# Two PSUM banks in turn for the side jobs of a streamed attention

## What was changed

The side jobs of the stream take banks 7 and 5 in turn, save in the slots where token 0's products need bank 5, where all go to bank 7. A job waits for the job that last used its bank (and, in bank 5, for the reader of token 0's products). Token 0's products wait for the last job in bank 5. Jobs that so far relied on an earlier bank wait get the wait for their input written out. All readers of bank 7 now read the bank of their job.

```diff
+def bank_shared(slot):
+    return slot not in FIRST_VALUES and not any(first_key_slot(g) <= slot <= post_slot(g) for g in range(GROUPS))
+
+def job_banks():
+    banks_, last = [], 7
+    for i, job in enumerate(JOBS):
+        if i >= FIRST_JOBS:
+            last = 5 if last == 7 and bank_shared(job[0]) and job[0] < STREAM else 7
+            banks_.append(last)
+        else:
+            banks_.append(i)
+    return banks_
+
+JOB_BANKS = job_banks()
+
 def job_bank(i):
-    return i if i < FIRST_JOBS else 7
+    return JOB_BANKS[i]
+
+def bank_of(kind, n, c):
+    return job_bank(job_of(kind, n, c)) * BANK
+
+def previous_in_bank(i):
+    return next((k for k in range(i - 1, FIRST_JOBS - 1, -1) if job_bank(k) == job_bank(i)), FIRST_JOBS - 1)
+
+def last_in_bank(bank, slot):
+    return max((k for k in range(FIRST_JOBS, len(JOBS)) if job_bank(k) == bank and JOBS[k][0] <= slot), default=None)
+
+def first_keys_through(i):
+    return sum(first_key_slot(g) < JOBS[i][0] for g in range(GROUPS))
...
                 def wait_bank(i):
-                    before = i - 1
+                    before = previous_in_bank(i)
+                    if job_bank(i) == 5 and first_keys_through(i):
+                        pe_.wait_ge(first_added, first_keys_through(i))
+                    if job_bank(i) == 5 and before < FIRST_JOBS:
+                        pe_.wait_ge(fuse_sb, 4)
+                        return
+                    if job_bank(i) == 5:
+                        pe_.wait_ge(first_value_sb, sum(v <= JOBS[i][0] for v in FIRST_VALUES))
+                    wait_job(before)
+
+                def wait_job(before):
                     kind, c = JOBS[before][2], JOBS[before][4]
...
                         for j in range(3):
-                            at = 7 * BANK + j * D
+                            at = job_bank(i) * BANK + j * D
                             last = nc.tensor.transpose(ps[0:T, at:at + D], oT[:, c % 2, T * j:T * (j + 1)], ident[:])
...
                     if kind == "s":
+                        pe_.wait_ge(tokens_sb, NC + c // 6 + 1)
                         return similarities(c)
                     if kind == "d":
+                        pe_.wait_ge(tokens_sb, NC + c + 1)
                         return look_hidden(c)
...
+                    if (kind, n) in (("v", H0), ("k", 4), ("q", 3 * NC + NC)):
+                        pe_.wait_ge(tokens_sb, NC)
...
                 def first_values(n):
                     pe_.wait_ge(first_token_ready, n + 1)
                     if n == 1:
                         pe_.wait_ge(first_added, NC)
+                    wait_job(last_in_bank(5, FIRST_VALUES[n]))
...
                 def first_keys_T(g):
...
                     if g >= 1:
                         pe_.wait_ge(first_added, g)
+                    wait_job(last_in_bank(5, first_key_slot(g)))
```

More of the change, by code:

```diff
@@ L291, in moved_through, with similarity_bank @@
     return 16 * sum(moves_of(k) for k in range(i + 1) if is_pair(JOBS[k]) and (n - pairs_before(k)) % STAGED == 0)
-def job_bank(i):
-    return i if i < FIRST_JOBS else 7
+def bank_shared(slot):
[10 more added lines that the diff above has]
+JOB_BANKS = job_banks()
+def job_bank(i):
+    return JOB_BANKS[i]
+def bank_of(kind, n, c):
+    return job_bank(job_of(kind, n, c)) * BANK
+def similarity_bank(n):
+    return job_bank(job_of("s", 0, n)) * BANK if any(job[2:] == ("s", 0, n) for job in JOBS) else 7 * BANK
+def previous_in_bank(i):
[4 more added lines that the diff above has]
+    return sum(first_key_slot(g) < JOBS[i][0] for g in range(GROUPS))
 def vit_kernel(nc, x, cls_tok, W, Wq, Wk, Wv, Wo, bo, gamma, beta, W_q, keys, down, up, qkv,
@@ L861, in sims_out @@
                     act.wait_ge(top_ready, n - 1)
-                copy(sims[:, n % 2, :], ps[0:T, 7 * BANK:8 * BANK]).then_inc(sim_sb, 1)
+                copy(sims[:, n % 2, :], ps[0:T, similarity_bank(n):similarity_bank(n) + BANK]).then_inc(sim_sb, 1)
             def look_exp(n):
@@ L872, in look_hidden @@
                 tiles = hexp[:, g // NC, 3 * (g % NC):3 * (g % NC) + 3, :]
-                copy(tiles.rearrange("p t c -> p (t c)"),
-                     ps[0:T, 7 * BANK:7 * BANK + 3 * NCAND]).then_inc(hidden_sb, 1)
+                first = bank_of("d", 0, g) if g < GROUPS_IN else 7 * BANK
+                copy(tiles.rearrange("p t c -> p (t c)"), ps[0:T, first:first + 3 * NCAND]).then_inc(hidden_sb, 1)
             def look_tokens(g):
@@ L879, in look_tokens @@
                 c = g % NC
-                copy(xnT_look[:, CH * c:CH * (c + 1)], ps[:, 7 * BANK:7 * BANK + CH]).then_inc(tokens_sb, 1)
+                first = bank_of("x", 0, g) if g < GROUPS - 1 else 7 * BANK
+                copy(xnT_look[:, CH * c:CH * (c + 1)], ps[:, first:first + CH]).then_inc(tokens_sb, 1)
             def gelu(n):
@@ L901, in values_out @@
                     for j in range(3):
-                        last = nc.scalar.activation(value_sb[:, j, :], ps[0:T, 7 * BANK + j * D:7 * BANK + (j + 1) * D],
+                        first = bank_of("o", 0, cc) + j * D
+                        last = nc.scalar.activation(value_sb[:, j, :], ps[0:T, first:first + D],
                                                     ACT.Copy, scale=rrec[:, at + j:at + j + 1])
@@ L908, in high_part @@
                     _, _, kind, n, c = JOBS[i]
+                    at = job_bank(i) * BANK
                     if kind == "o":
@@ L922, in high_part @@
                         act.wait_ge(tokens_ps, c + 1)
-                        copy(xnT_peer[:, CH * c:CH * (c + 1)], ps[:, 7 * BANK:7 * BANK + CH]).then_inc(tokens_sb, 1)
+                        copy(xnT_peer[:, CH * c:CH * (c + 1)], ps[:, at:at + CH]).then_inc(tokens_sb, 1)
                         return
@@ L931, in high_part @@
                         copy(xnT[0:NCAND, CH * c:CH * (c + 1)],
-                             ps[0:NCAND, 7 * BANK:7 * BANK + CH]).then_inc(own_wexpT_sb, 1)
+                             ps[0:NCAND, at:at + CH]).then_inc(own_wexpT_sb, 1)
                         return
@@ L937, in high_part @@
                         act.wait_ge(xnT_ps[2], c + 1)
-                        copy(xnT[:, CH * c:CH * (c + 1)], ps[:, 7 * BANK:7 * BANK + CH]).then_inc(xnT_ready[2], 1)
+                        copy(xnT[:, CH * c:CH * (c + 1)], ps[:, at:at + CH]).then_inc(xnT_ready[2], 1)
                         return
@@ L944, in high_part @@
                                w_sim[:, 0:BANK], w_sim[:, BANK:2 * BANK])[c]
-                        copy(dst, ps[:, 7 * BANK:7 * BANK + dst.shape[1]]).then_inc(setup_sb, 1)
+                        copy(dst, ps[:, at:at + dst.shape[1]]).then_inc(setup_sb, 1)
                         return
@@ L1236, in own_step @@
                     dve.wait_ge(own_eout_ps, c + 1)
-                    nc.vector.tensor_tensor(tiles, ps[0:T, 7 * BANK:7 * BANK + 3 * D], tiles,
+                    nc.vector.tensor_tensor(tiles, ps[0:T, bank_of("u", 0, c):bank_of("u", 0, c) + 3 * D], tiles,
                                             ALU.add).then_inc(own_added, 1)
@@ L1359, in stream @@
                         for j in range(3):
+                            first = bank_of("o", 0, cc) + j * D
                             last = nc.vector.scalar_tensor_tensor(
-                                y[:, 3 * c + j, :], ps[0:T, 7 * BANK + j * D:7 * BANK + (j + 1) * D],
+                                y[:, 3 * c + j, :], ps[0:T, first:first + D],
                                 rrec[:, at + j:at + j + 1], y[:, 3 * c + j, :], ALU.mult, ALU.add)
@@ L1726, in look_weights @@
                     pe_.wait_ge(setup_sb, 4)
-                first = 7 * BANK
+                first = bank_of("w", 0, c)
                 if c < 2:
@@ L1785, in similarities @@
                 t, side = n // 2 % NT, n % 2
-                mm(ps[0:T, 7 * BANK:8 * BANK], xnT_look[:, T * t:T * (t + 1)],
+                mm(ps[0:T, similarity_bank(n):similarity_bank(n) + BANK], xnT_look[:, T * t:T * (t + 1)],
                    w_sim[:, side * BANK:(side + 1) * BANK]).then_inc(sim_ps, 1)
@@ L1845, in own_job @@
                     tiles = range(3 * c, 3 * c + 3)
-                    first = 7 * BANK
+                    first = bank_of(kind, 0, c)
                     if kind == "e":
@@ L1893, in job @@
                         for j in range(3):
-                            last = nc.tensor.transpose(ps[:, 7 * BANK + T * j:7 * BANK + T * (j + 1)],
+                            at = job_bank(i) * BANK + T * j
+                            last = nc.tensor.transpose(ps[:, at:at + T],
                                                        xn[:, 3 * c + j, :], ident[0:T, 0:T])
@@ L2030, in look_hidden @@
                     t = 3 * (g % NC) + j
-                    at = 7 * BANK + j * NCAND
+                    at = (bank_of("d", 0, g) if g < GROUPS_IN else 7 * BANK) + j * NCAND
                     last = mm(ps[0:T, at:at + NCAND], xnT_look[:, T * t:T * (t + 1)], w_down[:])
```

(3 more changed lines are left out.)

## The program it belongs to

```python
h = cls_token ++ (x @ W + pe)                      # (8, 1025, 128)
h = h + L0_attn(layernorm(h))                      # 8 heads, K=64, V=128
h = h + L0_ffn(layernorm(h))                       # product-key experts
h = h + L1_attn(layernorm(h))
h = h + L1_ffn(layernorm(h))

def L0_attn(x):
    q, k, v = x @ Wq, x @ Wk, x @ Wv
    scores = einsum('bqhk,bshk->hbqs', q, k) / 8
    scores = where(scores == 0, -1e9, scores)
    o = einsum('hbqs,bshd->bqhd', softmax(scores), v) @ Wo + bo
    y = o + x
    return (y - mu) * rsqrt(var + 1e-6) * gamma + beta

def L0_ffn(x):
    q = x @ W_q                                    # 2 x 8 heads x 64
    sim = einsum('pbnhd,hkpd->pbnhk', q, keys)     # 64 keys on each side
    # top 16 of each side, top 16 of their sums, gelu(x . w_down), softmax, sum of w_up
```

## Where the time went without the edit

| | before |
|---|---|
| median of three runs | 1099.82 us (1098.42 to 1100.45) |
| the profiled execution | 1101.11 us, span 1099.2 us |
| TensorE matmul busy | 908.9 us, 83% of the span, x5130 |
| VectorE busy | 827.5 us, 75% |
| ScalarE busy | 683.7 us, 62% |
| GpSimd busy | 201.2 us, 18% |
| granted TensorE clock, mean of the slowest core | 0.921 |

### One profiled run, no edit

One profiled execution on the slowest core, in us unless ns is written; L12 is line 12 of the kernel. 1 busy time (PEld: TensorE's weight loads), 2 busy tenths in 40 slices (PEclk: granted clock), 3 DMA queues, 4 the chain that ended last, 5 costly groups with the idle time before them and its releaser, 6 DMA issues. The chain is left out here.

```text
span 1099.2 us, 16831 instructions; the slowest of 8 cores (1093.7 to 1099.2 us)
## 1 busy us (share of the span) xinstructions
PE 908.9 (83%) x5130; PEld 671.5 (61%) x5130; DVE 827.5 (75%) x3404; ACT 683.7 (62%) x1114; POOL 201.2 (18%) x296
## 2 busy tenths in 40 slices
PE   2689999999988999899879997883668447899896
PEld 2468877877767767676667775651436324555554
DVE  1356556677997979987999899958996569777761
ACT  0278878899878878788869875842223122454453
POOL 0000000003213232323413331331564000000000
PEclk9889999999999999999999998996778668899997
DMA  4332111111122121111111111000000100000000
GB/s 115 80 90 65 39 27 28 31 46 26 40 65 65 37 54 27 26 27 26 27 27 27 27 26 26 1 1 1 1 1 5 22 4 1 1 1 1 1 8 13
DMA packets 40696, 31.21 MB, mean 28 GB/s; under 512 B 16579, under 2 KB 40222, under 8 KB 40606
## 3 DMA queue, kind: packets, MB, share of 16 engines
q1 hardware_dynamic: 39302, 29.02, 11.8%
q10 hardware_dynamic: 1304, 1.11, 0.4%
HBM read 4.36 MB, written 0.52 MB: 4 GB/s over the span
## 5 line engine op out<-in xcount | busy, mean ns | idle before, releaser
L1719 PE MATMUL ps<-pt_whole,v_all 128*128 128x342 f32 x768 | 250.4, 459 | 0.0
L835 ACT ACTIVATE rings<-ps 114x1026 f32<-114x1026 f32 (+1 forms) x146 | 150.0, 1027 | 60.3 <-PE ps L1719 36.3
L1374 DVE CUSTOM_DVE_ANT_0 rings<-rings 114x1025 f32<-114x1025 f32 x144 | 183.0, 1271 | 5.0
L975 ACT ACTIVATE rings<-rings,rowmax 114x1025 f32<-114x1025 f32 x144 | 166.4, 1156 | 24.6 <-DVE rowmax L1374 24.5
L1719 PEld LDWEIGHTS ps<-pt_whole,v_all 128*128 128x128 f32 x768 | 143.8, 195 | 57.2 <-issue 4.2
L835 ACT ACTIVATE pt_whole<-ps 128x912 f32<-128x912 f32 x144 | 134.2, 932 | 39.9 <-PE ps L1999 39.9
L1999 PEld LDWEIGHTS ps<-ident,rings 114*128 114x128 f32 x1152 | 124.7, 140 | 39.3 <-ACT rings L975 3.3
L1999 PE MATMUL ps<-ident,rings 114*128 114x114 f32 x1152 | 136.1, 261 | 2.4 <-ACT pt_whole L835 2.3
L1082 ACT ACTIVATE big<-ps 114x684 f32<-114x684 f32 (+1 forms) x108 | 75.0, 739 | 89.7 <-PE ps L1719 89.5
L1371 DVE TENSOR_SCALAR rings<-rings 114x1025 f32<-114x1025 f32 x144 | 101.4, 704 | 37.0 <-ACT rings L835 23.1
L1719 PE MATMUL ps<-k_all,q_high 128*114 128x342 f32 x432 | 114.0, 373 | 7.1 <-DMA q_rest<-pair_rest 6.7
(11 more groups left out here) (284 smaller groups left out, 1521.2 us busy)
## 6 DMA issues: line engine op xcount, KB each, us to landing
q_high<-pair_high SPq DMA_DIRECT2D x96, 85.5 KB, 2.1
q_rest<-pair_rest SPq DMA_DIRECT2D x96, 85.5 KB, 2.2
k_all<-pair_high SPq DMA_DIRECT2D x48, 85.5 KB, 2.1
k_all<-pair_rest SPq DMA_DIRECT2D x48, 85.5 KB, 2.2
base<-in_position_table SPq DMA_DIRECT2D x1, 513.0 KB
w_vo<-in_L_attn_Wv ACTq DMA_DIRECT2D x1, 512.0 KB
w_o<-in_L_attn_Wo ACTq DMA_DIRECT2D x1, 512.0 KB
routes<-in_L_ffn_W_q SPq DMA_DIRECT2D x2, 256.0 KB
```

The costliest lines, as they stand in the source:

```text
L835: return nc.scalar.activation(dst, src, ACT.Copy)
L975: nc.scalar.activation(mrow(u), mrow(u), ACT.Exp, bias=rowmax[:, u % UNITS:u % UNITS + 1], scale=-1.0, accum_out=rowsum[:, u % UNITS:u % U ...
L1374: nc.vector.tensor_tensor_reduce(out=mrow(s), in0=ring[:, s % 2, 0:SEQ], in1=mrow(s), scale=-1.0 / math.sqrt(K0), scalar=3.0e38, op0=ALU.a ...
L1719: return nc.tensor.matmul(out_, lhsT, rhs, start=start, stop=stop)
```

## Measured

Change in run time: -2.5%.

The changed kernel takes 1072.91 us (median; 1099.87 us before), a ratio of 0.9751 with a 95% interval of 0.9734 to 0.9768: 27 us less, where 11 us were forecast. Executions in which one die ran at a lower clock than the other are left out of every ratio here, so that a median can stand apart from it.

The account below looks back on a forecast made before the run. It took TensorE as the limit early in the stream, then TensorE and VectorE holding each other. Of 23.7 us of waits, 19 go and 13 gain; less 2 us of cost, 11 us, giving 1089 us, range 1078 to 1099.

Parts of the forecast that it names:

- The early stretch: Stream from 150 to 300 us: TensorE itself is the limit, busy 147.48 of 150 us, so earlier job starts gain nothing.
- The four listed waits: TensorE between side jobs, 150 to 750 us: v_all 7.8, pair_rest 7.4, sims 4.6 and 3.9 us, 23.7 us together.
- 19 of them removed: Of the 23.7 us of waits, 19 us go; around token 0's products one bank remains.
- 13 of the 19 us as a gain: In the stream, only 13 us of the 19 us removed shorten the path, since VectorE must still mask the scores.
- the next limit: Stream from 300 to 750 us: VectorE, called 89% busy, limits the kernel once scores come sooner.
- The 2 us of cost for token 0's products: Added wait ahead of six groups of token 0's products and the jobs behind them, some 2 us in all.
- The way to a slower kernel: Token 0's late VectorE adds hold bank 5: six waits up to 2.5 us, giving 1105 us; slower by over 0.2%: 0.10.

## Looking back

### Why the prediction was wrong

The main cause of the 27 us is that side jobs of TensorE no longer wait until ScalarE or VectorE has read the job just before. With the two banks kept in turn but that wait put back, the kernel was as slow as before (ratio 1.000, 0.9986 to 1.0014). Direction and mechanism of the prediction stood: it named this wait and put the gain in the stream. Its size, 11 us, was under half of the measured one, and the measured 1072.9 us lies below its range of 1078 to 1099.

**The early stretch was written off: the step that failed first.** The prediction held that TensorE is the limit early in the stream, being busy for 147.48 of 150 us from 150 to 300 us, so that nothing that lets a job start sooner pays there. Slot 56 starts at 288.6 us before and at 279.4 us after: 9 us, a third of the gain. Most of it (6.8 us, or 5.6 between cores at an equal clock) came before 158 us, in slots 0 to 23, and the prediction's rows began at 150 us. So it did not read a stretch with 42 side jobs in 24 slots, one of the two densest; the other is slots 64 to 79, with 32 jobs in 16 slots and 9 us of gain (7 at an equal clock). In slots 0 to 23 TensorE was idle for 5.2 of 102 us, 4.2 of them for pair_rest. The share of busy time misled as well: in those slots, on two cores with a clock of 0.99 each, busy time itself fell from 95.19 to 93.06 us for the same matmuls. With two banks in slots 0 to 55 alone the kernel took 0.9937 (0.9913 to 0.9961) of the time before, so this part pays to the end.

**The four listed waits stood for the later stretch, and both steps made with them missed.** The prediction took 23.7 us of four listed waits from 150 to 750 us and called 19 of them removed. In the same part of the changed kernel the four come to 10.8 us, so 12.9 went: v_all from 7.8 to 1.5 and sims ahead of transposes from 4.6 to none, but pair_rest only from 7.4 to 5.4, and the other wait for sims stayed at 3.9. The wait for oT, which no bank holds, rose from 8.4 to 13.3 us. The prediction then took 13 of the 19 us as a gain, since VectorE, called 89% busy (its rows give 88%, 395.35 of 450 us), would become the next limit. That 13 is also about what the four waits lost is luck. From slot 48 to 143 the gain is 18 us: TensorE's idle time there fell by 13.1 us (46.7 to 33.6), and its booked busy time by another 4.9 us (410.3 to 405.4), with about as long at the lower clock in both. With two banks from slot 56 on alone, the kernel took 0.9825 (0.9783 to 0.9867) of the time before, 19 us. VectorE did not stop the gain: in the last stretch, 94% busy before and 95% after, the same slots still went from 185 to 179 us, with VectorE's idle time down from 11.7 to 8.7 us.

**Busy time had no term in the sum.** Over the stream it fell by 8.2 us, 7 of them at an equal clock. One stall that is listed as 0.35 us cost 0.50 us from start to start, since without it the next matmul starts 0.16 us before the booked end of the last. The list of waits has 52 stalls in the stream before and 27 after, so such overlaps would make up some 4 of the 7 us; this is an estimate from that one pair. Key projections were also booked shorter, 479 ns before and 452 after at full clock. What makes up the rest is open.

**The 2 us of cost for token 0's products did not show.** In the changed kernel TensorE has no listed idle time ahead of token 0's matmuls, and a kernel with both banks and still more waits than the changed one (186 instructions more than before) was within 1.5 us of the one before. The way to a slower kernel, VectorE's late adds holding bank 5 at six places for up to 2.5 us each, did not come about: no wait in the list is put down to these adds. The listed waits for pair_rest fell in number from 15 to 2, though one of the two left is 4.3 us.

**The clock is a small part at most.** The granted clock of the stream is 0.97 both before and after, and 0.921 over the span in both. On the two cores shown, the lower level takes 38 us of the stream before and 34 us after. Against a core of the kernel before with 33 us of it, the stream is still 25 to 26 us shorter, so between 1 and 2 us of the stream's 27 are the clock.

No single reader was to blame. Freed from the wait behind projections of keys and queries alone (40 jobs) the kernel gained 7 us, behind products of values alone (45 jobs) 6 us, behind all others alone (86 jobs) 11 us: 0.12 to 0.17 us for each job freed. A listed wait was a poor measure of one kind: when pair_rest's wait was cut from 11.6 to 1.0 us, the wait for v_all grew from 9.0 to 14.0 us, and the kernel gained 7.

The Trainium skill has the rule for this in "Perfetto Trace Analysis", section "Matmuls": independent matmul groups should rotate through different PSUM banks, so that the evacuation of one overlaps the next group's matmuls. This case's runs agree, with 27 us for the second bank.

### What to carry to other kernels

When many small jobs wait for a single buffer, read the view of waits over the whole stretch in which the jobs run, all of its rows, and count the jobs as well (here 171 of them, 0.16 us each on average). The view gave nearly all of TensorE's idle time (52.9 of 53.6 us), but not what a stall adds to booked busy time. Do not write off a stretch because the engine is 95 to 98% busy in it, nor discount a gain because another engine is 90% busy; ask whether that engine has idle time that ends when the first one delivers. Before two stretches are compared, compare their clocks, on other cores too. To test whether a second buffer pays through its place or through its wait, keep the place and put the wait back.

### What the runs showed of the hardware

Booked busy time of TensorE depends on stalls at an unchanged number of matmuls. In slots 0 to 23 it was 95.19 us before and 93.06 us after, on cores with a clock of 0.99 each and 585 matmuls each. At full clock the key projections of these slots went from a mean of 479 to 452 ns. Of the raw difference on the slowest cores, 8.2 us over the stream, about 1 us is time at the lower clock. Putting 186 more instructions, mostly waits, into the kernel changed its time by less than 0.2%.
